# A macaron transformer kernel: where value projections, transposes, the first maximum row and VectorE's combines stand in the program

## What was changed

It moves steps; no operation is added or dropped. On TensorE the value projection of group 0 comes ahead of the transpose of group 2, and group 3's transpose comes behind group 2's value projection and blocks. ScalarE and VectorE follow. The first half of the first maximum row is finished behind block 15, turned and copied ahead of the last value projection, and moved ahead of the second operand set's loads. In the slots of the shared expert, sums, statistics and transposes stand one slot later or in slots of their own, and VectorE's combine of group 2 moves behind the slots.

```diff
@@ -1783,10 +1783,10 @@
                         sp_load_half(sp, 0, 0, q)
             for par in range(2):
                 sp.wait_ge(scratch_done[par], 48 * (2 * NG + 1))
+            sp_max_row(sp, 0, 0, 0)
             sp.wait_ge(v_ready, NG)
             sp_const_rows(sp, 1)
             sp_load_half(sp, 0, 1, 0)
-            sp_max_row(sp, 0, 0, 0)
             sp_load_half(sp, 0, 1, 1)
             sp_max_row(sp, 0, 0, 1)
             with sp.Fori(0, NQ // 2 - 1) as i:
@@ -1846,9 +1846,9 @@
                 return run
 
             pool_fetch(pool, 0)
-            pool_fetch(pool, 1, {2: root(4)})
+            pool_fetch(pool, 1, {3: root(4)})
             pool_fetch(pool, 2)
-            pool_fetch(pool, 3, {1: root(5)})
+            pool_fetch(pool, 3, {3: root(5)})
             root(6)()
             root(7)()
 
@@ -1946,24 +1946,26 @@
             def pe_qk_pair(a, o):
                 return [lambda e: pe_qk(e, a, o), lambda e: pe_qk(e, a, o + 1)]
 
-            pe_shared(pe, 0, 2, {6: [lambda e: pe_q_turn(e, 0)], 8: pe_qk_pair(0, 0), 9: pe_qk_pair(0, 2),
+            pe_shared(pe, 0, 2, {7: [lambda e: pe_q_turn(e, 0)], 9: pe_qk_pair(0, 0), 10: pe_qk_pair(0, 2),
                                   11: [lambda e: pe_q_turn(e, 1)]})
             for o in range(4):
                 pe_qk(pe, 1, o)
+            pe_v(pe, 0)
             pe_q_turn(pe, 2)
-            pe_v(pe, 0)
             pe_v(pe, 1)
             for a in range(2, NG):
                 for o in range(4):
                     pe_qk(pe, a, o)
                     pe_qkv_blocks(pe, a, o)
+                if a == NG - 1:
+                    pe.wait_ge(p32_done, 4 * a + 3)
+                    pe_max_end(pe, 0, 0)
+                pe_v(pe, a)
+                pe_qkv_blocks(pe, a, 4)
                 if a == 2:
                     pe_q_turn(pe, 3)
-                pe_v(pe, a)
-                pe_qkv_blocks(pe, a, 4)
             pe.wait_ge(v_done, NG + 1)
-
-            pe_max_end(pe, 0, 0)
+            pe.wait_ge(mT_done, 1)
             pe.wait_ge(vones_done, 1)
             pe_unit(pe, 0, 0, 0, prev=False)
             with pe.Fori(0, NQ // 2 - 1) as i:
@@ -2058,23 +2060,25 @@
             def act_qk_pair(a, o):
                 return [lambda e: act_qk(e, a, o), lambda e: act_qk(e, a, o + 1)]
 
-            act_shared(act, 2, {6: [lambda e: act_scale(e, 0)], 7: [lambda e: act_q_high(e, 0), act_stored],
-                                8: act_qk_pair(0, 0), 9: act_qk_pair(0, 2), 10: [lambda e: act_scale(e, 1)]})
+            act_shared(act, 2, {7: [lambda e: act_scale(e, 0)], 8: [lambda e: act_q_high(e, 0), act_stored],
+                                9: act_qk_pair(0, 0), 10: act_qk_pair(0, 2) + [lambda e: act_scale(e, 1)]})
             act_q_high(act, 1)
-            act_scale(act, 2)
             for o in range(4):
                 act_qk(act, 1, o)
+                if o == 1:
+                    act_scale(act, 2)
+            act_v(act, 0)
             act_q_high(act, 2)
             act_scale(act, 3)
-            act_v(act, 0)
             act_v(act, 1)
             for a in range(2, NG):
                 for o in range(4):
                     act_qk(act, a, o)
+                if a == NG - 1:
+                    act_max_end(act, 0, 0, 0)
+                act_v(act, a)
                 if a == 2:
                     act_q_high(act, 3)
-                act_v(act, a)
-            act_max_end(act, 0, 0, 0)
             act_unit(act, 0, 0, prev=False)
             with act.Fori(0, NQ // 2 - 1) as i:
                 act_unit(act, 2 * i + 1, 1)
@@ -2245,14 +2249,14 @@
             def dve_low_pair(a, o):
                 return [lambda e: dve_qk_low(e, a, o), lambda e: dve_qk_low(e, a, o + 1)]
 
-            dve_shared(dve, 2, {4: [lambda e: dve_combine(e, 0), lambda e: dve_moments(e, 4, 0)],
-                                5: [lambda e: dve_shift(e, 0)],
-                                7: [lambda e: dve_shared_sum(e, 2, 2), lambda e: dve_q_low(e, 0)],
-                                8: [lambda e: dve_combine(e, 1), lambda e: dve_moments(e, 5, 1)],
-                                9: dve_low_pair(0, 0) + [lambda e: dve_shift(e, 1)],
-                                10: dve_low_pair(0, 2) + [lambda e: dve_combine(e, 2)],
-                                11: [lambda e: dve_moments(e, 6, 2)]})
+            dve_shared(dve, 2, {4: [lambda e: dve_combine(e, 0)], 5: [lambda e: dve_moments(e, 4, 0)],
+                                6: [lambda e: dve_shift(e, 0)], 7: [lambda e: dve_shared_sum(e, 2, 2)],
+                                8: [lambda e: dve_q_low(e, 0), lambda e: dve_combine(e, 1)],
+                                9: [lambda e: dve_moments(e, 5, 1)],
+                                10: [lambda e: dve_shift(e, 1)] + dve_low_pair(0, 0), 11: dve_low_pair(0, 2)})
             dve_q_low(dve, 1)
+            dve_combine(dve, 2)
+            dve_moments(dve, 6, 2)
             dve_shared_sum(dve, 3, 3)
             dve_shift(dve, 2)
             dve_combine(dve, 3)
@@ -2267,12 +2271,13 @@
                 for o in range(4):
                     for v in blocks_after(a, o):
                         dve_max_block(dve, 0, v)
+                        if v == LIGHT - 1:
+                            dve_max_end(dve, 0, 0)
                     dve_qk_low(dve, a, o)
+                for v in blocks_after(a, 4):
+                    dve_max_block(dve, 0, v)
                 if a == 2:
                     dve_q_low(dve, 3)
-                for v in blocks_after(a, 4):
-                    dve_max_block(dve, 0, v)
-            dve_max_end(dve, 0, 0)
             dve_max_end(dve, 0, 1)
             dve_unit(dve, 0, prev=False)
             with dve.Fori(0, NQ // 2 - 1) as i:
```

## The computation

```python
x = x + 0.5 * L0_ffn(layernorm(x))
x = x + L0_attn(layernorm(x))                 # recurrent mixing
x = x + 0.5 * L0_ffn(layernorm(x))
x = x + 0.5 * L1_ffn(layernorm(x))            # 8 experts, top 2, plus a shared expert
x = x + L1_attn(layernorm(x))                 # 16 heads of 16, causal, ALiBi
x = x + 0.5 * L1_ffn(layernorm(x))

# L1_ffn:
y = einsum('ne,enc->nc', combine, experts(xf)) + sigmoid(xf @ shared_gate_w.T) * shared(xf)
# L1_attn:
q, k, v = (x @ Wq.T + bq), (x @ Wk.T + bk), (x @ Wv.T + bv)     # split into heads
scores = where(causal, -inf, q @ k.T / sqrt(16)) + alibi
out = softmax(scores) @ v @ Wo.T + bo
```

## The kernel as it stood

| what | before |
|---|---|
| median of 3 runs | 986.55 us (985.2 to 989.64) |
| the profiled execution's own time | 988.12 us |
| span of its trace | 986.4 us |
| PE busy | 856.7 us (87%) |
| DVE busy | 636.3 us (65%) |
| ACT busy | 500.8 us (51%) |
| POOL busy | 212.8 us (22%) |
| mean granted TensorE clock | 0.958 |

### Its profile

One profiled execution on the slowest core, in us unless ns is written; L12 is line 12 of the kernel. 1 busy time (PEld: TensorE's weight loads), 2 busy tenths in 40 slices (PEclk: granted clock), 3 DMA queues, 4 the chain that ended last, 5 costly groups with the idle time before them and its releaser, 6 DMA issues.

```text
span 986.4 us, 19259 instructions
## 1 busy us (share of the span) xinstructions
PE 856.7 (87%) x6378; PEld 498.9 (51%) x6378; DVE 636.3 (65%) x1486; ACT 500.8 (51%) x999; POOL 212.8 (22%) x239
## 2 busy tenths in 40 slices
PE   4989898888899989685999999999885598899995
PEld 2665665654577755353433333333334354677663
DVE  6788788776444456756767776776427596344456
ACT  4645455543355435452766666666663253455421
POOL 1101111363000066100121112112101345000173
PEclk9999999999999999698999999999996899999998
DMA  9398200121233324254001001100000112333243
GB/s 344 118 411 339 88 1 2 44 76 65 65 123 120 103 81 139 70 140 127 20 19 36 19 17 35 35 18 17 1 1 1 44 49 81 101 126 123 83 127 118
DMA packets 56301, 86.95 MB, mean 88 GB/s; under 512 B 7908, under 2 KB 44900, under 8 KB 56036
## 3 DMA queue, kind: packets, MB, share of 16 engines
q1 hardware_dynamic: 49648, 68.96, 21.1%
q0 software_dynamic: 6144, 16.79, 5.4%
q10 hardware_dynamic: 432, 0.17, 0.1%
HBM read 41.00 MB, written 45.35 MB: 88 GB/s over the span
## 4 chain that ended last, share of the span: by engine, by line
PE 57%; DVE 26%; issue 6%; ACT 6%; POOL 3%; DMA 2%; SPq 0%; DVEq 0%; ACTq 0%
PE mid L653 8%; PE ybank L1538 7%; PE mid L599 7%; DVE mxs L1465 6%; PE ybank L675 5%; PE mid L1456 5%; PE ybank L616 4%; PE low L1503 3%; PE low L643 3%; PE ybank L561 2%; DVE x L1173 2%; PE mid L545 2%; PE mid L664 2%; POOL scratch_tokens L1209 2%; PE ybank L1503 1%
## 5 line engine op out<-in xcount | busy, mean ns | idle before, releaser
L1465 DVE TENSOR_REDUCE mxs<-mid 128x1 f32<-128x256 f32 (+7 forms) x256 | 182.5, 754 | 67.2 <-PE mid L1458 67.0
L1516 ACT ACTIVATE shared<-low 128x512 f32<-128x512 f32 (+2 forms) x192 | 91.4, 505 | 62.5 <-PE low L1503 62.3
L616 PE MATMUL ybank<-wh,shared 128*128 128x256 f16 (+1 forms) x384 | 74.9, 283 | 17.7 <-DVE shared L1138 12.1
L1184 DVE SCALAR_TENSOR_TENSOR shared<-mid,shared 128x176 f32<-128x176 f32 x78 | 26.7, 342 | 93.7 <-ACT shared L852 93.7
L653 PE MATMUL mid<-wh,shared 128*128 x312 | 85.5, 321 | 0.0
L835 ACT ACTIVATE shared<-mid 128x512 f32<-128x512 f32 (+1 forms) x48 | 28.5, 596 | 103.3 <-PE mid L599 103.2
L1217 POOL DMA_INDIRECT shared<-scratch_outputs,shared x32 | 31.4, 980 | 211.3 <-DMA scratch_outputs<-hT 202.3
L1209 POOL DMA_INDIRECT scratch_tokens<-stage,shared x64 | 64.8, 1012 | 52.5 <-DVE shared L976 34.6
L848 ACT COPY shared<-low 128x512 f16<-128x512 f16 x78 | 45.7, 586 | 58.0 <-PE low L643 57.8
L1147 DVE SCALAR_TENSOR_TENSOR shared<-mid,shared 128x512 f32<-128x512 f32 (+1 forms) x48 | 33.2, 691 | 59.4 <-PE mid L599 43.9
L599 PE MATMUL mid<-xTh,wh 128*128 128x512 f16 x176 | 68.4, 389 | 1.6 <-DVE shared L1147 1.6
(11 more groups left out here) (305 smaller groups left out, 2013.5 us busy)
## 6 DMA issues: line engine op xcount, KB each, us to landing
scratch_tokens<-shared SPq DMA_DIRECT2D x34, 512.0 KB, 7.3
stage<-in_w SPq DMA_DIRECT2D x20, 535.5 KB, 6.8
hT<-scratch_tokens SPq DMA_DIRECT2D x78, 128.0 KB, 2.0
scratch_outputs<-hT SPq DMA_DIRECT2D x78, 128.0 KB, 2.0
scratch_operands<-hT SPq DMA_DIRECT2D x48, 128.0 KB, 1.8
shared<-scratch_operands SPq DMA_DIRECT2D x16, 208.0 KB
x<-in_x SPq DMA_DIRECT2D x4, 512.0 KB, 9.3
out_x<-x SPq DMA_DIRECT2D x4, 512.0 KB, 3.1
```

The source lines that it names most:

```text
L616: last = nc.tensor.matmul(ybank[:, t // 2, (t % 2) * D:(t % 2 + 1) * D], us[r_, q % 3, t * P:(t + 1) * P], ws[r_, O_SP + c * D:O_SP + (c + ...
L1465: nc.vector.tensor_reduce(mxs[:, v:v + 1], flat[:, 0:(qt + 1) * P], AX.X, ALU.max).then_inc(mx_done, 1)
L1516: nc.scalar.activation(prob_t[s % 3][:, j, c0:512], s_bank[e % 3][:, c0:512], ACT.Exp, scale=1 / SS).then_inc(exp_done, 1)
```

## Measured

The edit hardly moved the run time (+0.41%).

The change made the kernel slower: 991.70 us (988.91 to 993.43, 19 runs) against 987.88 us before (984.57 to 990.08, 19 runs), a ratio of 1.0041 with a 95% interval of 1.0031 to 1.005. The profiled execution took 991.44 us, and its span is 989.7 us (986.4 before). The busy time of the engines hardly moved, so most of the loss is waiting.

A forecast was written before the change was run, and what follows sets the result against it. Between 355 and 470 us engines hand work on in turn and TensorE waits at four places. The value projection's 3 us less 2 for group 3's transpose, plus 2.5 for the row, give some 3.5 us: 983.0 us, range 977 to 988.

The forecast's parts named there:

- the prediction's sum: Between 355 and 470 us: 1 us left of the value projection's gain plus 2.5 us for the row, some 3.5 us.
- the late transpose: Group 3's transpose, copy and subtraction, formerly hidden behind a value projection, open ahead of the next projection: some 2 us lost.
- the early maximum row: At unit 0's first scores, the row no longer queues behind the loads: 2.5 us gained of a 5.2 us wait.
- the steps in the slots of the shared expert: Spread combines remove most of TensorE's 5.7 us waits for VectorE; gain expected lost ahead of group 1's low parts.
- the prediction's own way to the other side: Group 3's late transpose opens its whole round of about 4 us, VectorE's low parts come 3 us later: some 990 us.
- within 0.5%: Outcome class for the whole kernel: time within 0.5% of before, chance 0.55; faster by more 0.36, slower by more 0.09.
- The value projection's 3 us: Group 0's 4.43 us value projection fits TensorE's 4.3 us wait at group 2's transpose; about 3 us reach the first maximum block.
- The rest: What remains of the value projection's gain beyond about 3 us ends at the operands' loads, which don't move.
- the first low half of group 1: VectorE's subtraction for group 1's keys and queries, at 411.98 us before: expected at the same moment, give or take 1 us.
- The spread combines: On VectorE at the shared expert's projections: remove most of TensorE's two waits, 5.7 us together, a gain expected to be lost.

## Afterwards

### Why the prediction was wrong

The prediction was 983.0 us, 3.5 us faster, with a range up to 988; measured were 991.70 us against 987.88 us, slower by 0.41%. The main cause is one part of the change: group 3's transpose moved behind group 2's value projection and maximum blocks. With that part alone undone the kernel took 987.57 us, 1.0001 of the time before (0.9989 to 1.0012); with that part alone put into the kernel before it took 991.68 us, 1.0048 (1.0029 to 1.0067). Against the prediction's sum, three terms were off in the traces: the late transpose cost some 2.3 us more than it was priced at, the early maximum row won 2.5 us less, and the steps in the slots of the shared expert, held to cost nothing, lost 2.70 us.

**The transpose's round was priced at 2 us and cost 4.3 us.** The round is the transpose on TensorE, a copy on ScalarE and a subtraction on VectorE. The prediction saw that it would lie open ahead of group 3's projection, and that before it had been hidden behind the value projection; the mechanism was right and the size was not. In the trace the three steps took 0.90, 1.02 and 1.24 us in a row, and TensorE waited 2.4 us of it. What the prediction left out is what TensorE's clock did. It fell from 2.4 to 1.2 GHz within that gap, and the projection took 2.74 us instead of 1.29. From group 2's last subtraction of a projection's low half to group 3's first it was 12.91 us instead of 8.63. In the profiled execution with the late transpose alone the clock didn't fall, and it was 11.00 us: 2.4 us are the round itself. Two executions in which the clock fell had 12.65 and 12.91 us, so I estimate the clock at 1.7 to 1.9 us. The Trainium skill ("TensorE: Matmul & The Clock Gate", section "What's actually happening") says that the engine's recent activity sets its clock, and that the chip's measuring isn't tied to the kernel's start. The traces fit this: after the same idle time of 2.36 to 2.37 us the clock fell in two profiled kernels and stayed up in a third.

**This was the prediction's own way to the other side.** It named the late transpose with some 990 us as the strongest way to a slower time, yet ended its range at 988. Its chance of 0.09 was for slower by over 0.5%; the measured 0.41% lies in the class "within 0.5%", which had 0.55. Half of the transpose's cost had been booked, at 2 us, and set off against gains of which one was real in its stretch (2.99 us, below) and one nothing at all.

**The row counted for 2.5 us was worth nothing.** The first scores of attention unit 0 had waited 5.2 us for the first maximum row. The prediction saw that unit 0 needs the loads of the second operand set right behind its first score, and still counted about half of that wait as gained. In fact the loads, not the row, set that time altogether. SyncE can't issue them before VectorE's last low half of group 3 is stored: that part ended at 457.97 us before and at 461.91 us after, the store took 1.7 to 1.8 us, and unit 1's first maximum block, which needs the loads, came 10.28 and 10.37 us behind that part. With the row ahead TensorE makes its first score early and then waits 6.2 us for the load instead. With the transpose put back and the row sent behind the loads again, the kernel took 988.05 us, 1.0003 of the time before, against 987.57 us and 1.0001 with the row ahead. With 704 of the 720 KB of bands left out of those loads, the block came 2.4 us earlier and the kernel took 985.86 us, 0.9985 (0.9971 to 1.0). So the row had been waiting behind the loads, and nothing was waiting for the row alone. The Trainium skill ("DMA: Bandwidth & Descriptors", section "Queues, rings and completion order") says that each transfer engine takes up a ring's work in the order in which it was queued. The runs agree: the 4 KB of the row landed 1.8 us behind their issue ahead of the loads and 6.3 us behind it after them.

**The value projection's 3 us came as forecast, and were spent before they counted.** The prediction moved group 0's value projection into a wait of TensorE and expected 3 us of it at the first maximum block. Taken from the first low half of group 1, that block came 2.99 us earlier. The rest was expected to end at the operands' loads: TensorE stood 2.03 us ahead of the block, which by the program waits for those loads there, though the trace names no releaser. Part of the 4.43 us that the projection took before was the clock: it ran mostly at 1.2 GHz then, and took about 2.8 us at 2.4 GHz in its new place. But the first low half of group 1, expected within 1 us of its old time, came 54.80 us behind the combine of group 0 (the adding of the experts' outputs) instead of 52.10. The spread combines did remove the two old waits of TensorE for VectorE, and VectorE then stood still itself: 3.19 us for GpSimd's root, which now came behind the last gather, and 5.93 us for ScalarE. Putting the root back gave 1.55 us of it at this place, and no time at the end (991.45 us, 1.0048). That the slots' loss and the projection's gain cancel is read from these traces; no run moved either of them alone. The new gap of 2.03 us also cost something: the clock fell behind it, and the next six multiplications took 2.17 us, against 1.29 us in two executions in which it stayed up.

### What to carry to other kernels

When a step is moved out of a waiting engine's way, follow all engines of its round: a transpose that needs a copy and a subtraction on two other engines must be issued ahead of enough independent work on TensorE to hide these two, here 2.3 us behind the 2.6 us of a value projection. Ask of each wait named in a profile what else would be missing if it ended: a small transfer that lands behind large ones looks like the cause and may be only the last in the queue. Where idle time of TensorE can pull the clock down, price that too: here some 1.7 to 1.9 us on top of a gap of 2.4 us, in executions in which the clock fell.

### What the runs showed of the hardware

After an idle time of TensorE of 2.37 us its granted clock fell to 0.50 for nearly seven microseconds, and after the same gap, 2.36 us, another execution kept 1.00 throughout. The gap ahead of the first maximum block shows the same: the clock fell behind 1.55, 1.57, 2.03 and 2.07 us in four profiled kernels and stayed at 1.00 behind 2.13 and 2.52 us in two others, so the length of the gap alone didn't decide it. And the loads didn't shrink with their bytes: with 704 of 720 KB of bands left out, the operand's transfer that ended TensorE's wait still landed 4.50 us behind its issue, and only 2.4 us were won.
